# Batch 1's routing steps ahead of the first expert tile, two inverse deviations inside batch 0's scatter, expert numbers packed in words

## The chip, the core and the metric

One core of a Trainium2 chip runs the whole program. The metric is device time in microseconds of one execution. The engines are TensorE (PE, with its weight loads listed as PEld and its sequencer as PEldq), VectorE (DVE), ScalarE (ACT), GpSimd (POOL) and SyncE (SP, which only issues DMAs here). Each engine runs its own list of instructions in order and waits on semaphores for the others.

## What is computed

Two batches of 1024 tokens, 128 wide, go through a global attention with a residual, then through a mixture of 8 experts (two chosen per token) with a residual. Cut to what matters:

```python
x = x + tanh(beta * (s + global_influence + softmax(s @ W_J.T @ s.T * scale) @ s))   # s from layernorm(x)
xn = layernorm(x).reshape(-1, 128)                      # 2 x 1024 tokens
scores = softmax(xn @ gate_w.T)                         # 8 experts
top_scores, sel = top_k(scores, 2)
h = silu(xn_sorted @ w1[e]) * (xn_sorted @ w3[e])       # hidden 256, rows sorted by expert
out = x + sum_k top_scores[k] * (h @ w2[e])
```

## The kernel before, in words

**Groups.** The 16 tiles of 128 tokens form four groups of four tiles; groups 0 and 1 are batch 0, groups 2 and 3 batch 1. For each group the attention result goes through `OT` (transposes back), `tanh_arg` (L656 and L661), `tanh`, `residual`, `stats` (the second layernorm's mean and variance, L609 and L612), `inv_std` on GpSimd (L346 and L347: add epsilon, power -1/2; number 4+g of the trace's eight), `normalise` (L619), `X2` (transposes), `LG` (logits, L1038) and `take_logits` (L676).

**Routing of a batch.** With both groups' logits there, DVE runs `gate_max`, `choose_first` and `choose_second` (L690 to L713: first and second expert of each token). PE's `R` (L1049 to L1054) counts tokens per expert and ranks, DVE's `place` (L735 to L749) makes of it the row ("slot") of each token copy in a table sorted by expert, and `tile_table` (L754 to L759) the expert number of each of the batch's 23 tiles of 128 slots. `gate_values` (L719 to L723) makes the two weights of a token and needs `gate_softmax_exp` from ACT (L503).

**Scatter and tiles.** GpSimd's `scatter(b)` (L399) writes the normed tokens to a DRAM table `xs` with 16 indirect DMAs of 128 rows: 8 tiles of tokens, two copies each. It waits for `slots_ready` of the batch, and the copy's rows for `again_ready`. SP's `load_rows(b)` (L318) then waits for all 16 and loads the table back in three chunks of 4, 6 and 13 tiles. The 46 expert tiles (23 per batch) run as a software pipeline: PE transposes the rows (`slotT`, L1103), ACT and DVE split them into a high and a low part (`slotT_hi` L549, `slotT_lo` L857), PE multiplies with the expert's packed w1 and w3 (`gate_up`, L1118 to L1120), ACT and DVE make the hidden rows (`silu` L545, `hidden` L852), PE transposes and multiplies them with w2 (`hiddenT` L1125, `down` L1133), DVE copies the result out (`evac_y` L862), and GpSimd puts it in the order of tokens with one indirect DMA per tile (`place_outputs`, L409). ACT then loads batch 1's placed rows (L292), and ACT and DVE weight and add them; SP writes the output. Results wait for GpSimd in 26 places.

**What sets the order.** Each engine's order is written by hand. PE's last attention matmuls are followed by the lists `EARLY`, `MIDDLE` and `LATE`, which say which of `OT`, `X2`, `LG` and `R` come before the first tile, inside the start of it, and behind tile 0 or 2. GpSimd runs `scatter(0)`, `inv_std(6)`, `inv_std(7)`, `scatter(1)`, then `place_outputs` of both batches:

```python
            scatter(0)
            inv_std(GROUPS + 2)
            inv_std(GROUPS + 3)
            scatter(1)
            for b in range(NB):
                place_outputs(b)
```

So GpSimd has 32 scatters and 46 placements in one row. The expert of a tile is a PE register: `experts_of` (L1095) reads six of the table at the start and then one more in each tile, six tiles ahead.

Of the kernel before, what the change touches and what calls it, by code (L numbers as in the profile page):

```python
# [18 lines left out]
E = 8  # L19
# [24 lines left out]
QUAD = 4  # L44
AHEAD = 6
PEELED = 2 * QUAD
# [4 lines left out]
C_ID, C_TRI, C_DESC, C_LT, C_DEST, C_EMPTY, C_J = 0, 128, 256, 264, 328, 344, 344 + ST  # L51
C_COLS = C_J + ST


def constants():

    c = np.zeros((P, C_COLS), np.float32)
    c[:, C_ID:C_ID + P] = np.eye(P)
    c[:, C_TRI:C_TRI + P] = np.triu(np.ones((P, P)), 1)
    c[:, C_DESC:C_DESC + E] = np.arange(E, 0, -1)  # L60
    c[:, C_LT:C_LT + E * E] = np.tril(np.ones((E, E)), -1).reshape(-1)


    k, t = np.arange(K)[None, :, None], np.arange(NT)[None, None, :]
    c[:, C_DEST:C_DEST + K * NT] = (ST * P + k * N + np.arange(P)[:, None, None] * NT + t).reshape(P, K * NT)
    c[:, C_EMPTY:C_EMPTY + ST] = np.arange(ST) * P + np.arange(P)[:, None]
    c[:, C_J:C_J + ST] = np.arange(ST)
    return c
# [12 lines left out]

EARLY = [("OT", 3), ("X2", 2), ("LG", 2)]
MIDDLE = [("X2", 3)]
LATE = {0: [("LG", 3)], 2: [("R", 1)]}
ORDER = (START + [use for i in range(TILES) for use in BEFORE.get(i, []) + AFTER.get(i, [])] + EARLY + MIDDLE +
         [use for t in sorted(LATE) for use in LATE[t]])

# [19 lines left out]
def build(nc, x, wpack, cst, w13, w2, xs, placed, out):  # L107
    ctx = ExitStack()
    with ctx:
# [67 lines left out]
        gb_row = gb[0:1, :, :].rearrange("p b d -> p (b d)")  # L177
        cmpj = gb_row[:, 0:ST * E].rearrange("p (j e) -> p j e", e=E)
        tabf = gb_row[:, ST * E:ST * (E + 1)]
        prod = meanb[:].rearrange("p (k t e) -> p k t e", k=K, e=E)  # L180
# [149 lines left out]
        def _(pool):  # L330
# [59 lines left out]

            def scatter(b):

                pool.wait_ge(slots_ready, b + 1)
                pool.wait_ge(xs_zeroed[b], 16)
                for t in range(NT):
# [48 lines left out]
        def _(act):  # L444
# [79 lines left out]
            for i in range(TILES):  # L524
# [37 lines left out]
            silu(0, 0)  # L562
            for kind, n in MIDDLE:
                evacuate(kind, n)
            slotT_hi(2, 0)
            copy_again(3)
            for t in range(PEELED):
                if t >= 1:
                    evac_hT(t - 1, (t - 1) % 2)
                silu(t + 1, (t + 1) % 2)  # L570
                slotT_hi(t + 3, (t + 3) % 2)
                for kind, n in LATE.get(t, []):
                    evacuate(kind, n)
            with act.Fori(PEELED // QUAD, SLOT_TILES // QUAD - 1) as r:
# [22 lines left out]
        def _(dve):  # L597
# [274 lines left out]
            slotT_lo(1, 1)  # L872
            normalise(GROUPS + 3)
            slotT_lo(2, 0)
            hidden(0, 0)
            for t in range(PEELED):
                if t >= 2:
                    evac_y(t - 2, t % 2, t - 2)
                hidden(t + 1, (t + 1) % 2)
                slotT_lo(t + 3, (t + 1) % 2)  # L880
                for kind, n in LATE.get(t, []):
                    evacuate(kind, n)
                    if kind == "R":
                        tile_table(n)
                if t == 1:
                    choose_second()

# [40 lines left out]
        def _(pe):  # L928
# [163 lines left out]

            def experts_of(first, n):

                _, e = nc.values_load_multi_w_load_instructions(  # L1095
                    tab[0:1, bass.ds(first, n)], engines=[mybir.EngineType.PE], min_val=0, max_val=E - 1,
                    skip_runtime_bounds_check_because="the table is cut off at the last expert")
                return e

# [98 lines left out]
```

## Time and profile before

| what | value |
|---|---|
| median of 3 runs (lowest, highest) | 217.09 us (215.93 to 218.36) |
| the profiled execution | 215.84 us |
| its span in the trace | 214.0 us |
| mean granted TensorE clock | 0.924 |
| PE busy | 174.0 us, 81% |
| DVE busy | 136.9 us, 64% |
| ACT busy | 102.3 us, 48% |
| POOL busy | 118.1 us, 55% |

Times in the trace count from the start of the span. The shares are averages over stages that differ: attention until about 98 us, then the change to the experts, the expert tiles from about 111 to 197 us, and the end.

### The profile page before, as it was taken

How to read it: one execution, taken by the hardware profiler on the slowest of the kernel's cores; microseconds unless marked ns; L12 is line 12 of the kernel's file. 1: busy time of each engine (PE TensorE's matmuls, PEld its weight loads, DVE VectorE, ACT ScalarE, POOL GpSimd, SP SyncE). 2: the span in 40 equal slices, each digit the busy share in tenths (PEclk: the TensorE clock that was granted, in tenths of full speed). 3: DMA queues.
4: the chain of work that ended last, by engine and by line, in shares of the span. 5: the costliest groups of instructions: out<-in, count | busy, mean ns of one | idle time of the engine just before them, and what ended most of it. 6: DMA issues, size and time to landing. Idle time of an engine off the chain costs nothing.

```text
span 214.0 us, 3599 instructions
## 1 busy us (share of the span) xinstructions
PE 174.0 (81%) x1071; PEld 138.8 (65%) x1071; DVE 136.9 (64%) x408; ACT 102.3 (48%) x254; POOL 118.1 (55%) x137
## 2 busy tenths in 40 slices
PE   8579759999989599998079799999999999995000
PEld 3248547999977399896056677777777777883000
DVE  2977989755769987786344974455444555497224
ACT  2144648456566453661127345555555555565022
POOL 1686904692228602777620057777777777777700
PEclk9999999999999969999956969999999999999555
DMA  6999990101000000111190001115811127123263
GB/s 223 373 250 157 161 170 13 49 5 49 0 0 3 2 0 0 58 56 51 38 277 9 0 25 52 62 49 153 232 60 53 51 66 237 56 74 100 74 186 122
DMA packets 19760, 19.23 MB, mean 90 GB/s; under 512 B 1856, under 2 KB 16832, under 8 KB 19616
## 3 DMA queue, kind: packets, MB, share of 16 engines
q1 hardware_dynamic: 15872, 12.37, 25.0%
q0 software_dynamic: 2496, 5.13, 7.5%
q10 hardware_dynamic: 1376, 1.52, 2.2%
q8 instruction: 10, 0.16, 0.3%
q14 instruction: 6, 0.05, 0.1%
HBM read 9.80 MB, written 9.21 MB: 89 GB/s over the span
## 4 chain that ended last, share of the span: by engine, by line
PE 54%; DVE 18%; POOL 13%; issue 6%; DMA 5%; ACT 2%; POOLq 1%; ACTq 0%; DVEq 0%
PE S L1133 11%; POOL xs L399 7%; DVE x_normed L619 6%; PE S L1120 5%; PE S L1118 4%; PE S L1119 4%; POOL placed L409 4%; PE PT L1125 4%; PE PT L1003 3%; PE PT L1103 2%; PE MI L937 2%; PE MI L938 2%; PE MI L939 2%; DVE pT_lo L651 2%; PE S L937 2%
## 5 line engine op out<-in xcount | busy, mean ns | idle before, releaser
L409 POOL DMA_INDIRECT placed<-probs_and_stage,output_rows x46 | 44.1, 958 | 14.0 <-issue 12.2
L852 DVE TENSOR_TENSOR x_normed_T<-x_normed_T,S 128x256 f32<-128x256 f32 x46 | 19.3, 420 | 30.5 <-ACT x_normed_T L545 30.4
L1133 PE MATMUL S<-w_rows,probs_and_stage 128*128 x184 | 32.5, 300 | 1.4 <-ACT probs_and_stage L553 1.1
L1133 PEld LDWEIGHTS S<-w_rows,probs_and_stage 128*128 128x128 f32 x184 | 24.5, 193 | 13.6 <-issue 13.1
L399 POOL DMA_INDIRECT xs<-x_normed,slots x16 | 15.8, 986 | 29.4 <-DVE slots L749 25.2
L553 ACT COPY probs_and_stage<-PT 128x256 f32<-128x256 f32 x46 | 17.2, 374 | 22.8 <-PE PT L1125 22.8
L651 DVE TENSOR_TENSOR pT_lo<-PT,pT_hi 128x512 fp32r<-128x512 f32 x32 | 20.5, 681 | 8.0 <-ACT pT_hi L477 7.9
L477 ACT CAST pT_hi<-PT 128x512 fp32r<-128x512 f32 x32 | 17.4, 591 | 16.7 <-PE PT L1003 16.7
L545 ACT ACTIVATE x_normed_T<-S 128x256 f32<-128x256 f32 x46 | 17.7, 384 | 15.1 <-PE S L1120 15.0
L1118 PE MATMUL S<-w_hi,e_hi 128*128 x46 | 22.8, 497 | 0.0
L644 DVE TENSOR_REDUCE neg_max<-S 128x1 f32<-128x1024 f32 x16 | 19.5, 1217 | 1.5 <-PE S L939 1.3
L470 ACT ACTIVATE probs_and_stage<-S,neg_max 128x1024 f32<-128x1024 f32 x16 | 18.1, 1130 | 4.7 <-DVE neg_max L644 4.7
L1003 PE MATMUL PT<-constants,probs_and_stage 128*128 128x128 f32 x128 | 18.1, 286 | 1.6 <-DVE pT_lo L651 1.3
L1120 PE MATMUL S<-w_lo,e_hi 128*128 x46 | 19.0, 414 | 0.0
L1119 PE MATMUL S<-w_hi,e_lo 128*128 x46 | 18.7, 407 | 0.0
L937 PE MATMUL MI<-pT_hi,v_hi 128*128 128x256 f32 x64 | 18.5, 289 | 0.1
L938 PE MATMUL MI<-pT_lo,v_hi 128*128 128x256 f32 x64 | 18.1, 283 | 0.0
L939 PE MATMUL MI<-pT_hi,v_lo 128*128 128x256 f32 x64 | 18.1, 283 | 0.0
L1003 PEld LDWEIGHTS PT<-constants,probs_and_stage 128*128 128x128 f32 x128 | 14.9, 147 | 4.7 <-ACT probs_and_stage L470 3.3
L1125 PE MATMUL PT<-constants,x_normed_T 128*128 128x128 f32 x92 | 17.8, 276 | 0.0
L619 DVE TENSOR_SCALAR x_normed<-x_tokens,mean_var,rstd 128x128 f32<-128x128 f32 x32 | 14.1, 503 | 3.6 <-POOL rstd L347 3.5
L945 PE MATMUL MI<-constants,x_normed 128*128 128x128 f32 x32 | 6.0, 319 | 11.4 <-DVE x_normed L619 11.4
(126 smaller groups left out, 385.5 us busy)
## 6 DMA issues: line engine op xcount, KB each, us to landing
xs<-zero SPq DMA_DIRECT2D x2, 1483.5 KB, 22.9
probs_and_stage<-w SPq DMA_DIRECT2D x8, 256.0 KB, 6.0
pT_lo<-xs SPq DMA_DIRECT2D x2, 838.5 KB, 6.5
w_rows<-w SPq DMA_DIRECT2D x1, 1024.0 KB, 8.9
s_tokens<-placed SPq DMA_DIRECT2D x4, 256.0 KB, 4.1
out<-x_tokens SPq DMA_DIRECT2D x8, 128.0 KB
sT_hi<-placed ACTq DMA_DIRECT2D x4, 256.0 KB, 3.8
pT_lo<-xs SPq DMA_DIRECT2D x2, 387.0 KB, 4.1
```

The lines of the kernel that those rows point to most:

```text
L399: nc.gpsimd.indirect_dma_start(xs[b][:, :], bass.IndirectOffsetOnAxis(ap=slots[:, b, k, t:t + 1], axis=0), src, None).then_inc(scattered[b ...
L409: nc.gpsimd.indirect_dma_start(placed[b][:, :], bass.IndirectOffsetOnAxis(ap=dest[:, i:i + 1], axis=0), y[:, i % Y_PLACES, :], None).then_ ...
L619: ins = nc.vector.tensor_scalar(xn[:, i, 0:D], xt[:, i, :], mv[:, i, 0:1], rstd[:, i:i + 1], ALU.subtract, ALU.mult)
L651: nc.vector.tensor_tensor(pT_lo[part], PT[:, k, :].rearrange("p (c n) -> p c n", c=4), pT_hi[part].bitcast(F32), ALU.subtract).then_inc(pT ...
L937: pe.matmul(dst, w_hi, m_hi, start=start, stop=False)
L938: pe.matmul(dst, w_hi, m_lo, start=False, stop=False)
L1003: ins = pe.transpose(PT[:, k, m * P:(m + 1) * P], probs[:, i % 2, ch * P:(ch + 1) * P], ident)
L1118: pe.matmul(bank, gT_hi[:, u, :], hi, start=True, stop=False)
L1119: pe.matmul(bank, gT_lo[:, u, :], hi, start=False, stop=False)
L1120: pe.matmul(bank, gT_hi[:, u, :], lo, start=False, stop=True).then_inc(gu_full, 1)
L1125: ins = pe.transpose(PT[:, 1, u * H + k * P:u * H + (k + 1) * P], h[:, u, k * P:(k + 1) * P], ident)
L1133: ins = pe.matmul(S[:, 1, u * GW:u * GW + D], hT[:, u, k * P:(k + 1) * P], w2s[:, bass.ds(e, 1), k, :].rearrange("p a n -> p (a n)"), star ...
```

## The change

It does three things. First, `X2(3)`, `LG(3)` and batch 1's `choose_first` and `choose_second` move from among the first tiles to ahead of them; `R(1)` stands behind the first two `slotT`, and `place(1)` on DVE behind the first two `slotT_lo`. `gate_softmax_exp(0)` and `gate_values(0)` move up a little. Second, `inv_std(6)` runs after 10 of the 16 DMAs of `scatter(0)`, and `inv_std(7)` after 14. Third, the expert numbers of eight tiles are packed as octal digits into one word; PE reads three words per batch and takes each digit with a shift and a mask in its registers. The per-tile read of the table is gone.

```diff
-EARLY = [("OT", 3), ("X2", 2), ("LG", 2)]
-MIDDLE = [("X2", 3)]
-LATE = {0: [("LG", 3)], 2: [("R", 1)]}
+EARLY = [("OT", 3), ("X2", 2), ("LG", 2), ("X2", 3), ("LG", 3)]
...
-            def scatter(b):
+            def scatter(b, tokens):
...
-            scatter(0)
+            scatter(0, range(0, 5))
             inv_std(GROUPS + 2)
+            scatter(0, range(5, 7))
             inv_std(GROUPS + 3)
-            scatter(1)
+            scatter(0, range(7, NT))
+            scatter(1, range(NT))
...
             tanh(2)
+            gate_softmax_exp(0)
             evac_oT(3)
...
-                nc.vector.tensor_scalar(tab[:, b * ST:(b + 1) * ST], tabf, float(E - 1), None,
-                                        ALU.min).then_inc(table_ready, 1)
+                link(nc.vector.scalar_tensor_tensor(out=tabf, in0=tabf, scalar=float(E - 1),
+                                                    in1=c[0:1, C_PACK:C_PACK + WORDS * PACK],
+                                                    op0=ALU.min, op1=ALU.mult))
+                link(nc.vector.tensor_reduce(packed, tabf.rearrange("p (w j) -> p w j", j=PACK), AXX, ALU.add))
+                nc.vector.tensor_copy(tab[:, b * WORDS:(b + 1) * WORDS], packed).then_inc(table_ready, 1)
...
+            gate_values(0)
             tanh_arg(3)
-            gate_values(0)
             normalise(GROUPS + 2)
             residual(3)
             stats(GROUPS + 3)
             take_logits(2)
+            normalise(GROUPS + 3)
+            evacuate("LG", 3)
+            choose_second()
             slotT_lo(0, 0)
             slotT_lo(1, 1)
-            normalise(GROUPS + 3)
+            place(1)
             slotT_lo(2, 0)
...
+                if t == 2:
+                    tile_table(1)
...
-            def experts_of(first, n):
+            def experts_of(b):
...
+                return [(words[j // PACK] >> (3 * (j % PACK))) & (E - 1) for j in range(ST)]
...
             slotT(0)
             slotT(1)
+            R(1)
             gate_up(0, 0, ex[0], None)
-            for kind, n in MIDDLE:
-                do(kind, n)
             slotT(2)
...
-                if t + AHEAD == ST:
-                    pe.wait_ge(table_ready, NB)
-                if t + AHEAD < SLOT_TILES:
-                    ex += experts_of(t + AHEAD, 1)
+                if t + QUAD == ST:
+                    ex += experts_of(1)
```

GpSimd, at the end of batch 0's scatter. `xs0` and `xs1` are the tables of batch 0 and 1. Before:

```order
L399 DMA xs0<-x_normed,slots 2944x129
L399 DMA xs0<-x_normed_T,slots 2944x129
L346 TENSOR_SCALAR rstd<-mean_var 128x4
L347 TENSOR_TENSOR rstd<-rstd,minus_half 128x4
L346 TENSOR_SCALAR rstd<-mean_var 128x4
L347 TENSOR_TENSOR rstd<-rstd,minus_half 128x4
L399 DMA xs1<-x_normed,slots 2944x129
```

And now, from the first of the two pairs on:

```order
L347 TENSOR_SCALAR rstd<-mean_var 128x4
L348 TENSOR_TENSOR rstd<-rstd,minus_half 128x4
L401 DMA xs0<-x_normed,slots 2944x129
L401 DMA xs0<-x_normed_T,slots 2944x129
L401 DMA xs0<-x_normed,slots 2944x129
L401 DMA xs0<-x_normed_T,slots 2944x129
L347 TENSOR_SCALAR rstd<-mean_var 128x4
L348 TENSOR_TENSOR rstd<-rstd,minus_half 128x4
L401 DMA xs0<-x_normed,slots 2944x129
L401 DMA xs0<-x_normed_T,slots 2944x129
L401 DMA xs1<-x_normed,slots 2944x129
```

Six of batch 0's sixteen DMAs now stand behind the first pair, and two behind the second.

DVE, around batch 1's placing. `selected_bf` ends the choosing, `slots` ends the placing; `e_lo<-PT` is `slotT_lo`, `x_normed_T` is `hidden`, `probs_and_stage<-S` is `evac_y`. Before:

```order
L713 TENSOR_TENSOR selected_bf<-chosen 128x64
L862 COPY probs_and_stage<-S 128x128
L852 TENSOR_TENSOR x_normed_T<-x_normed_T,S 128x256
L857 TENSOR_TENSOR e_lo<-PT,e_hi 128x128
L735 SCALAR_TENSOR_TENSOR compare<-constants,MI 128x64
L738 TENSOR_REDUCE tiles_of_expert<-compare 128x8
L739 TENSOR_TENSOR compare<-tiles_of_expert,constants 128x64
L741 TENSOR_REDUCE first_tile<-compare 128x8
L742 SCALAR_TENSOR_TENSOR route_rows<-first_tile,MI 128x64
L746 TENSOR_TENSOR mean_bcast<-chosen,route_rows 128x128
L748 TENSOR_REDUCE slots_f<-mean_bcast 128x16
L749 TENSOR_SCALAR slots<-slots_f 128x16
```

And now:

```order
L713 TENSOR_TENSOR selected_bf<-chosen 128x64
L861 TENSOR_TENSOR e_lo<-PT,e_hi 128x128 x2
L735 SCALAR_TENSOR_TENSOR compare<-constants,MI 128x64
L738 TENSOR_REDUCE tiles_of_expert<-compare 128x8
L739 TENSOR_TENSOR compare<-tiles_of_expert,constants 128x64
L741 TENSOR_REDUCE first_tile<-compare 128x8
L742 SCALAR_TENSOR_TENSOR route_rows<-first_tile,MI 128x64
L746 TENSOR_TENSOR mean_bcast<-chosen,route_rows 128x128
L748 TENSOR_REDUCE slots_f<-mean_bcast 128x16
L749 TENSOR_SCALAR slots<-slots_f 128x16
L861 TENSOR_TENSOR e_lo<-PT,e_hi 128x128
L856 TENSOR_TENSOR x_normed_T<-x_normed_T,S 128x256 x2
```

Before, four `hidden` and one `evac_y` had gone ahead of the placing; now no `hidden` has.

PE, one tile of the steady run (`down`, `hiddenT`, `gate_up`, `slotT`). Before:

```order
L1095 TENSOR_LOAD tile_expert
L1133 ISA
L1133 MATMUL S<-w_rows,probs_and_stage 128x128
L1133 ISA
L1133 MATMUL S<-w_rows,probs_and_stage 128x128
L1125 MATMUL PT<-constants,x_normed_T 128x128 x2
L1118 ISA
L1118 MATMUL S<-w_hi,e_hi 128x512
L1119 MATMUL S<-w_hi,e_lo 128x512
L1120 REGISTER_ALU
L1120 MATMUL S<-w_lo,e_hi 128x512
L1103 MATMUL PT<-constants,pT_lo 128x128
```

And now:

```order
L1138 ISA
L1138 MATMUL S<-w_rows,probs_and_stage 128x128
L1138 ISA
L1138 MATMUL S<-w_rows,probs_and_stage 128x128
L1130 MATMUL PT<-constants,x_normed_T 128x128 x2
L1123 REGISTER_ALU x2
L1123 ISA
L1123 MATMUL S<-w_hi,e_hi 128x512
L1124 MATMUL S<-w_hi,e_lo 128x512
L1125 REGISTER_ALU
L1125 MATMUL S<-w_lo,e_hi 128x512
L1108 MATMUL PT<-constants,pT_lo 128x128
```

The read of the table ahead of `down` is gone, and two register operations stand ahead of `gate_up`.

## Rows read from the trace of the kernel before

**Rows 1.** Chain that ended last, at GpSimd's placements: start us, us, what

```profile
189.16 0.96 POOL placed L409
```

**Rows 2.** Timeline of POOL: start us, us, engine, line, operation [idle before <-releaser]

```profile
103.51 0.96 POOL L399 DMA_INDIRECT xs<-x_normed_T,slots  x1 [0.30 <-issue]
...
109.43 1.04 POOL L347 TENSOR_TENSOR rstd<-rstd,minus_half 128x4 f32<-128x4 f32 x1
124.58 1.13 POOL L399 DMA_INDIRECT xs<-x_normed,slots  x1 [14.12 <-DVE slots L749]
...
144.96 0.96 POOL L409 DMA_INDIRECT placed<-probs_and_stage,output_rows  x1 [0.30 <-issue]
...
201.78 0.96 POOL L409 DMA_INDIRECT placed<-probs_and_stage,output_rows  x1 [0.30 <-issue]
```

**Rows 3.** Timeline of DVE from batch 1's first to its second group

```profile
97.00 0.38 DVE L612 BATCH_NORM_AGGREGATE mean_var<-bn_stats 128x2 f32<-128x6 f32 x4
...
100.42 1.12 DVE L661 SCALAR_TENSOR_TENSOR tanh_arg_and_rows<-MI,exp_sums,s_tokens 128x128 f32<-128x128 f32 x4 [1.97 <-issue]
101.46 0.21 DVE L719 TENSOR_REDUCE route_cols<-route_rows 128x8 f32<-128x64 f32 x1
...
102.58 0.17 DVE L723 TENSOR_TENSOR gate_values<-slots_f,route_cols 128x16 f32<-128x16 f32 x1
105.99 1.11 DVE L619 TENSOR_SCALAR x_normed<-x_tokens,mean_var,rstd 128x128 f32<-128x128 f32 x4 [3.23 <-POOL rstd L347]
...
108.64 0.38 DVE L612 BATCH_NORM_AGGREGATE mean_var<-bn_stats 128x2 f32<-128x6 f32 x4
110.92 0.19 DVE L676 COPY logits<-MI 128x32 f32<-128x32 f32 x1 [1.90 <-PE MI L1038]
```

**Rows 4.** DMA issues: kernel's line, count, KB each, median us from issue to landing

```profile
pT_lo<-xs SPq DMA_DIRECT2D x2, 258.0 KB, 2.9
```

**Rows 5.** Timeline of SP: start of the loads of sorted rows

```profile
105.87 41.67 SPq L318 DMA_DIRECT2D pT_lo<-xs  x6
```

**Rows 6.** PE's sequencer at L1095: duration ns min/median/max, first and last start

```profile
L1095 PEldq TENSOR_LOAD <-tile_expert x41: 296/306/1028, 109.3 to 183.4; - x41
```

**Rows 7.** Chain that ended last, the first two slot transposes: start us, us, what

```profile
110.89 0.32 PE PT L1103
...
112.69 0.29 DVE e_lo L857
```

**Rows 8.** Timeline of DVE: batch 0's choosing and placing, then batch 1's placing

```profile
75.95 0.19 DVE L676 COPY logits<-MI 128x32 f32<-128x32 f32 x1 [0.28 <-PE MI L1038]
...
79.01 0.22 DVE L713 TENSOR_TENSOR selected_bf<-chosen 128x64 bf16<-128x64 f32 x1
...
122.19 0.22 DVE L735 SCALAR_TENSOR_TENSOR compare<-constants,MI 128x64 f32<-128x64 f32 x1
...
124.12 0.17 DVE L749 TENSOR_SCALAR slots<-slots_f 128x16 uint32<-128x16 f32 x1
```

**Rows 9.** Timeline of PE: the first matmul of batch 1's R

```profile
121.61 0.19 PE L1049 MATMUL MI<-selected_bf,tri_bf 128*128 128x64 bf16 x1 [1.44 <-DVE selected_bf L713]
```

**Rows 10.** Timeline of PE: gate_up of tiles 8, 40 and 45

```profile
130.79 0.48 PE L1118 MATMUL S<-w_hi,e_hi 128*128 x1
...
184.60 0.47 PE L1118 MATMUL S<-w_hi,e_hi 128*128 x1
...
192.01 0.48 PE L1118 MATMUL S<-w_hi,e_hi 128*128 x1
```

**Rows 11.** Busy time by stretch: us, PE, PEld, DVE, ACT, POOL, PEclk, DMA, GB/s

```profile
108.00:110.00 2.00, 1.23 (x7) 0.99 (x5) 0.99 (x8) 1.20 (x3) 0.81 (x2) 0.50 1.08 286
```

**Rows 12.** Timeline of DVE: the last result copy; and a normalise beside GpSimd

```profile
70.03 3.32 DVE L619 TENSOR_SCALAR x_normed<-x_tokens,mean_var,rstd 128x128 f32<-128x128 f32 x4
...
196.49 0.29 DVE L862 COPY probs_and_stage<-S 128x128 f32<-128x128 f32 x1 [0.92 <-PE S L1133]
```

**Rows 13.** Register operations of gate_up on PE's sequencer, ns min/median/max

```profile
L1120 PEldq ALU_OP  x46: 32/32/42, 112.2 to 191.7; - x46
```

More of the change, by code:

```diff
@@ L44 @@
 QUAD = 4
-AHEAD = 6
+PACK = 8
+WORDS = -(-ST // PACK)
 PEELED = 2 * QUAD
@@ L51 @@
 C_ID, C_TRI, C_DESC, C_LT, C_DEST, C_EMPTY, C_J = 0, 128, 256, 264, 328, 344, 344 + ST
-C_COLS = C_J + ST
+C_PACK = C_J + WORDS * PACK
+C_COLS = C_PACK + WORDS * PACK
 def constants():
@@ L66, in constants @@
     c[:, C_EMPTY:C_EMPTY + ST] = np.arange(ST) * P + np.arange(P)[:, None]
-    c[:, C_J:C_J + ST] = np.arange(ST)
+    c[:, C_J:C_J + WORDS * PACK] = np.arange(WORDS * PACK)
+    c[:, C_PACK:C_PACK + ST] = float(E) ** (np.arange(ST) % PACK)
     return c
@@ L80 @@
          12: 2 * [("AV", 2)], 13: 2 * [("AV", 2)], 14: 2 * [("AV", 3)], 15: 6 * [("AV", 3)]}
-EARLY = [("OT", 3), ("X2", 2), ("LG", 2)]
-MIDDLE = [("X2", 3)]
-LATE = {0: [("LG", 3)], 2: [("R", 1)]}
-ORDER = (START + [use for i in range(TILES) for use in BEFORE.get(i, []) + AFTER.get(i, [])] + EARLY + MIDDLE +
-         [use for t in sorted(LATE) for use in LATE[t]])
+EARLY = [("OT", 3), ("X2", 2), ("LG", 2), ("X2", 3), ("LG", 3)]
+ORDER = (START + [use for i in range(TILES) for use in BEFORE.get(i, []) + AFTER.get(i, [])] + EARLY + [("R", 1)])
 def banks():
@@ L177, in build @@
         gb_row = gb[0:1, :, :].rearrange("p b d -> p (b d)")
-        cmpj = gb_row[:, 0:ST * E].rearrange("p (j e) -> p j e", e=E)
-        tabf = gb_row[:, ST * E:ST * (E + 1)]
+        cmpj = gb_row[:, 0:WORDS * PACK * E].rearrange("p (j e) -> p j e", e=E)
+        tabf = gb_row[:, WORDS * PACK * E:WORDS * PACK * (E + 1)]
+        packed = gb_row[:, WORDS * PACK * (E + 1):WORDS * PACK * (E + 1) + WORDS]
         prod = meanb[:].rearrange("p (k t e) -> p k t e", k=K, e=E)
@@ L389, in residual @@
                                         ALU.add).then_inc(x1_ready, 1)
-            def scatter(b):
-                pool.wait_ge(slots_ready, b + 1)
-                pool.wait_ge(xs_zeroed[b], 16)
-                for t in range(NT):
+            def scatter(b, tokens):
+                if tokens.start == 0:
+                    pool.wait_ge(slots_ready, b + 1)
+                    pool.wait_ge(xs_zeroed[b], 16)
+                for t in tokens:
                     pool.wait_ge(again_ready, GB * b + t // GT + 1)
@@ L571, in _ @@
                 slotT_hi(t + 3, (t + 3) % 2)
-                for kind, n in LATE.get(t, []):
-                    evacuate(kind, n)
             with act.Fori(PEELED // QUAD, SLOT_TILES // QUAD - 1) as r:
@@ L754, in tile_table @@
                 link(nc.vector.tensor_tensor(ends[:], base[:], tiles_e[:], ALU.add))
-                link(nc.vector.tensor_tensor(cmpj, ends[0:1, :].unsqueeze(1).to_broadcast([1, ST, E]),
-                                             c[0:1, C_J:C_J + ST].unsqueeze(2).to_broadcast([1, ST, E]), ALU.is_le))
+                j = c[0:1, C_J:C_J + WORDS * PACK].unsqueeze(2)
+                link(nc.vector.tensor_tensor(cmpj, ends[0:1, :].unsqueeze(1).to_broadcast([1, WORDS * PACK, E]),
+                                             j.to_broadcast([1, WORDS * PACK, E]), ALU.is_le))
                 link(nc.vector.tensor_reduce(tabf, cmpj, AXX, ALU.add))
-                nc.vector.tensor_scalar(tab[:, b * ST:(b + 1) * ST], tabf, float(E - 1), None,
-                                        ALU.min).then_inc(table_ready, 1)
+                link(nc.vector.scalar_tensor_tensor(out=tabf, in0=tabf, scalar=float(E - 1),
[3 more added lines that the diff above has]
+                nc.vector.tensor_copy(tab[:, b * WORDS:(b + 1) * WORDS], packed).then_inc(table_ready, 1)
             def combine(t):
@@ L880, in _ @@
                 slotT_lo(t + 3, (t + 1) % 2)
[L881 to L886, printed above, removed]
+                if t == 2:
+                    tile_table(1)
             def loop(first, end, first_place):
@@ L1090, in _ @@
                     do(kind, n)
-            def experts_of(first, n):
[L1095 to L1098, printed above, removed]
+            def experts_of(b):
+                pe.wait_ge(table_ready, b + 1)
+                _, words = nc.values_load_multi_w_load_instructions(
+                    tab[0:1, bass.ds(b * WORDS, WORDS)], engines=[mybir.EngineType.PE], min_val=0,
+                    max_val=E ** PACK - 1,
+                    skip_runtime_bounds_check_because="each octal digit is cut off at the last expert")
+                return [(words[j // PACK] >> (3 * (j % PACK))) & (E - 1) for j in range(ST)]
             def slotT(t):
@@ L1143, in _ @@
             rows_there(0)
-            pe.wait_ge(table_ready, 1)
-            ex = list(experts_of(0, AHEAD))
+            ex = experts_of(0)
             slotT(0)
             slotT(1)
+            R(1)
             gate_up(0, 0, ex[0], None)
-            for kind, n in MIDDLE:
-                do(kind, n)
             slotT(2)
             for t in range(SLOT_TILES):
-                if t + AHEAD == ST:
-                    pe.wait_ge(table_ready, NB)
-                if t + AHEAD < SLOT_TILES:
-                    ex += experts_of(t + AHEAD, 1)
+                if t + QUAD == ST:
+                    ex += experts_of(1)
                 if t >= 2:
@@ L1166, in _ @@
                     slotT(t + 3)
-                for kind, n in LATE.get(t, []):
-                    do(kind, n)
             down(SLOT_TILES - 2, 0, ex[-2], SLOT_TILES - 3)
```

4 lines of the change are left out of this document (1 added, 3 removed).

## The prediction

> **What bounds the kernel now.** I read the chain of waits first. Its last part is GpSimd: one placement at 189.16 and from there one behind the other to the end [rows 1]. The chain hides how long this has been so, because it goes over to TensorE as soon as GpSimd has waited 0.01 us for a result. The timeline of POOL shows it. The first of batch 1's scatters starts at 124.58, the first placement at 144.96 and the last at 201.78 [rows 2]: 16 scatters in 20.38 us and 45 placements in 56.82 us, which is 1.263 us each, 0.96 of work and 0.30 between two. So from 124.58 to 202.74 GpSimd never rests, and all that follows (2.2 us for the last placement to land, batch 1's load, sum and output) takes 214.0 - 202.74 = 11.3 us. Ahead of it GpSimd had waited 14.12 us for batch 1's slots from DVE [rows 2]. The end is therefore set by the moment at which `slots` of batch 1 is written, 124.29 [rows 8], and not by TensorE, though that is 81% busy: its last result is copied out at 196.78 [rows 12], 5 us before GpSimd comes to it.
>
> **The change, part by part.**
>
> Batch 0's scatter is cut open. Its last DMA starts at 103.51 [rows 2], so its 10th ends at 103.51 - 6 x 1.263 + 0.96 = 96.89. `inv_std(6)` then waits for the statistics, ready at 97.38 [rows 3]. A pair takes 1.45 us: statistics at 109.02 [rows 3], power done at 110.47 [rows 2]. So it is done at 98.83, and four DMAs run from 99.13 to 103.88.
>
> DVE meanwhile has two more operations in `tile_table(0)`, and `gate_values(0)` ahead of `tanh_arg(3)`. DVE was free from 98.45 to 100.42 [rows 3]; the two operations (some 0.4 us) and the five of `gate_values` (101.46 to 102.75, 1.29 us) end at about 100.15, inside that idle time, so they cost nothing. Were that cover gone, they would cost 1.7 us here. `tanh_arg(3)` ends at 101.54. `normalise(6)` follows without the 3.23 us of waiting [rows 3], and ends at 102.65 where it ended at 107.10. From there to the next statistics took 1.92 us (107.10 to 109.02), which gives 104.6. GpSimd is free at 103.9, waits 0.7 us for them, finishes `inv_std(7)` at 106.05, and the last two DMAs run from 106.35 to 108.57. So batch 0's scatter ends 4.1 us later than before (104.47).
>
> The rows follow it. SP's load started at 105.87 [rows 5], 1.40 us after the last scatter; now at 109.97. The first chunk takes 2.9 us [rows 4], so 112.9. Then PE reads the packed words, three registers: between 0.30 us (one) and 1.03 us (six) [rows 6], I take 0.6. The first slot transpose comes at 113.7 instead of 110.8. Its bounds: 113.3 with the short read, and 115.0 if the whole 5.0 us from SP's start to the first transpose of before [rows 5, 7] are kept, though `LG(2)` lay in them.
>
> Batch 1's routing runs beside this. `normalise(7)` needs `inv_std(7)`, 106.05, and ends at 107.2. From the end of a normalise to the logits' copy it took 3.82 us (107.10 to 110.92 [rows 3]), at half the granted clock [rows 11]; batch 0's choosing took 3.28 us from copy to `selected_bf` [rows 8]. That gives 111.0 and 114.3. PE pauses twice for about 2 us around here, as in the run of before, so I take the half clock again; at the full one it would be 1.1 us less, 113.2, and then the rows are what comes last.
>
> DVE's `slotT_lo(0)` now stands behind the choosing, and starts at 114.5: rows and routing come together. From the first transpose to the end of the second `slotT_lo` took 2.1 us [rows 7], here 115.9. `R(1)` lies on PE behind the second transpose. Its first matmul came 0.58 us before `place` [rows 9, 8]; at half clock it is up to 1.2: `place(1)` starts at 116.0 to 116.5. It lasts 2.10 us (122.19 to 124.29 [rows 8]), and GpSimd follows 0.29 us later: 118.4 to 118.9, I take 118.7. **That is 5.9 us before 124.58**, and the wait of GpSimd falls from 14 us to 10. The bounds are 118.0 (short read, full clock) and 120.4 (rows at 115.0, half clock).
>
> From there GpSimd has 16 x 1.263 + 46 x 1.263 - 0.30 = 78.0 us to run, as before. It does so if the results are there. `hidden(0)` now waits on DVE behind `place(1)`, so tile 0 is ready at about 119.2, tile 2's `gate_up` starts at about 119.8, and `tile_table(1)`, six operations, puts some 1.7 us into DVE at tile 2: tile 3 at about 122.5. The tiles then cost what PE needs. From tile 8 to 40 one took (184.60 - 130.79) / 32 = 1.68 us, and from 40 to 45, where no table is read any more, (192.01 - 184.60) / 5 = 1.48 us [rows 10]. The read lasts 306 ns [rows 6] ahead of `down`; 0.20 us of it shows. In its place stand two register operations of 32 ns [rows 13], so I take 1.55. Tile 45 is at 122.5 + 42 x 1.55 = 187.6, and its copy ends 4.8 us later (192.01 to 196.78), at 192.4. GpSimd wants it at 195.6. PE's gain of 5 us is thus needed to keep up, and brings nothing beyond that. The other waits have room: batch 1's rows are scattered by 138.6 and back some 6 us later, and PE needs them at tile 20, near 149; the 26 places come free in time, since GpSimd is further ahead than before.
>
> The sum: 5.9 us off, with the last 11.3 us as they were. The profiled execution took 215.84 us, so it would take 209.9. That execution is 1.25 us below the median of the runs shown, 217.09, against which I predict: 211.2 us. With the bounds of the start, 4.2 to 6.6 us off, it is 210.5 to 212.9.
>
> **Rivals.**
>
> *TensorE takes the end over.* If dropping the read gives nothing, because the register operations or another wait take its place, a tile stays at 1.68 us: the last copy ends at 122.5 + 42 x 1.68 + 4.8 = 197.9, the last placement 1.3 us later at 199.1, and 3.6 us are gained: 213.5. For it: the added operations stand behind the wait for `hidden`, where the sequencer can't run ahead. Against: the last five tiles show what a tile costs without the read. The point from which PE decides is 1.63 us.
>
> *Slower: the tiles themselves get dearer.* From (201.5 - 4.8 - 122.5) / 42 = 1.77 us per tile on, the later start is not won back. If shift and mask stood bare ahead of each `gate_up` with ten times their own length, as the read does with a value that comes from memory, a tile would be at 1.85, the end at 206.3 and the time 3.5 us longer: 220.6. Nothing in the rows asks for that, but no row shows a matmul address made from a mask either.
>
> *DVE and GpSimd get in each other's way.* Both normalises now run beside GpSimd's DMAs; before they ran while it waited. Beside GpSimd's tensor operations one such group took 3.32 us instead of 1.11 [rows 3, 12]. Twice 2.2 us more, both on the path to the slots, would leave 5.9 - 4.2 = 1.7 us: 215.4. For it speaks that row, and against it that the statistics at 97.00, beside DMAs, took 0.38 us as they did at 108.64 with GpSimd idle [rows 3]. The range of this price is nothing to 4.4 us; I take nothing for the sum, since the DMAs hold GpSimd for descriptors and not for tiles of data. The Trainium skill (DMA: Bandwidth & Descriptors, "SWDGE vs HWDGE vs iDMA") says that GpSimd writes its descriptors into SBUF and that a two-port DVE operation locks it out meanwhile. By it each normalise would hold up a DMA by up to its own 1.1 us, and the sum would be 3.7 to 4.8 us instead of 5.9; no row here shows a normalise beside an indirect DMA.
>
> *The change doesn't do what it says.* `place(1)` still stands behind the first rows. If these landed 6 us later than I work out, slots would be as late as before and the time 217. Nothing speaks for so much.
>
> **Chances.** The forecast 0.66, TensorE 0.15, the collision 0.11, dearer tiles 0.04, no change 0.04. A measurement of this kernel can tell about 1% from no change, here 2.2 us. Faster by more: the forecast, TensorE and half of the collision, 0.86. Within 1%: the other half, no change, and a little of the dearer tiles, 0.10. Slower: 0.04. The range goes from 208.8 (6.6 us off, and a run on the low side, as the profiled one was) to 214.9, which takes in TensorE's case and part of the collision.
>
> **What would show it.** On POOL: batch 1's first scatter near 118.7 after a wait of about 10 us, and no gap from there on; `rstd` pairs at about 97.4 and 104.7. On DVE: `tanh_arg(3)` still at 100.4, `normalise(6)` at 101.5, `place(1)` from 116 to 118.6. On PE: first slot transpose at 113.7, tiles at about 1.55 us, no read within them. I am wrong if GpSimd waits for results between placements (TensorE's case), if a normalise takes over 1.5 us (the collision), or if the tail from the last placement is not 11.3 us.

## The result and the profile after

| | before | changed |
|---|---|---|
| median | 217.42 us (215.93 to 218.36, 4 runs) | 211.78 us (209.27 to 212.66, 4 runs) |
| ratio | | 0.9713, 95% interval 0.966 to 0.9766 |
| profiled execution, span | 215.84, 214.0 us | 211.52, 209.7 us |
| start of batch 0's first scatter (called T0 below) | 84.07 | 85.75 |

The change makes the kernel 2.9% faster; 5.9 us were predicted. Between the two medians it is 5.6 us, and 6.2 by the ratio, which leaves out one slow run of the changed kernel. The two profiled executions are only 4.3 us apart, because the changed one came to T0 1.68 us later, in a part of the program that the change leaves alone (last section). I therefore compare the traces by their time after T0, that is, each time less its own trace's T0.

The timeline of POOL in the changed kernel answers to [rows 2] and [rows 3]:

```profile
97.39 1.17 POOL L401 DMA_INDIRECT xs<-x_normed_T,slots  x1 [0.31 <-issue]
99.15 0.43 POOL L347 TENSOR_SCALAR rstd<-mean_var 128x4 f32<-128x4 f32 x1 [0.59 <-DVE mean_var L612]
...
106.08 0.23 POOL L347 TENSOR_SCALAR rstd<-mean_var 128x4 f32<-128x4 f32 x1 [0.17 <-DVE mean_var L612]
...
109.09 0.96 POOL L401 DMA_INDIRECT xs<-x_normed_T,slots  x1 [0.30 <-issue]
120.38 0.96 POOL L401 DMA_INDIRECT xs<-x_normed,slots  x1 [10.33 <-DVE slots L749]
...
140.58 0.96 POOL L411 DMA_INDIRECT placed<-probs_and_stage,output_rows  x1 [0.30 <-issue]
...
197.48 0.96 POOL L411 DMA_INDIRECT placed<-probs_and_stage,output_rows  x1 [0.30 <-issue]
```

GpSimd's wait for batch 1's slots is 10.33 us instead of 14.12. After T0, batch 0's last scatter starts at 23.34 (before 19.44), batch 1's first at 34.63 (before 40.51), the last placement at 111.73 (before 117.71). From batch 1's first scatter to the last placement it is 77.10 us, before 77.20: the whole row of 62 DMAs moved as one block, by 5.9 us. What follows the last placement is as long as before, 209.7 - 198.44 = 11.3 us.

DVE, the first lines answering to [rows 3], the last two to [rows 8]:

```profile
101.50 0.17 DVE L723 TENSOR_TENSOR gate_values<-slots_f,route_cols 128x16 f32<-128x16 f32 x1
101.71 0.18 DVE L656 RECIPROCAL exp_sums<-exp_sums 128x4 f32<-128x4 f32 x1
101.92 1.13 DVE L661 SCALAR_TENSOR_TENSOR tanh_arg_and_rows<-MI,exp_sums,s_tokens 128x128 f32<-128x128 f32 x4
102.96 1.11 DVE L619 TENSOR_SCALAR x_normed<-x_tokens,mean_var,rstd 128x128 f32<-128x128 f32 x4
...
107.47 1.34 DVE L619 TENSOR_SCALAR x_normed<-x_tokens,mean_var,rstd 128x128 f32<-128x128 f32 x4 [0.66 <-POOL rstd L348]
112.64 0.19 DVE L676 COPY logits<-MI 128x32 f32<-128x32 f32 x1 [3.83 <-PE MI L1041]
...
118.01 0.21 DVE L735 SCALAR_TENSOR_TENSOR compare<-constants,MI 128x64 f32<-128x64 f32 x1
...
119.92 0.17 DVE L749 TENSOR_SCALAR slots<-slots_f 128x16 uint32<-128x16 f32 x1
```

The 1.97 us of idle time ahead of `tanh_arg(3)` are full now, and it still starts where it did (16.17 after T0, before 16.35). `normalise(6)`, at 102.96, runs beside two indirect DMAs and takes 1.11 us, as it did with GpSimd idle; `normalise(7)`, at 107.47, takes 1.34.

PE's sequencer reads the three packed words once per batch (answers to [rows 6]). Below it, from the timeline of PE, `gate_up` of tiles 18 to 20 (answers to [rows 10]), and from that of DVE the last result copy (answers to [rows 12]):

```profile
L1099 PEldq TENSOR_LOAD <-tile_experts_packed x2: 785/877/969, 114.8 to 148.2; - x2
```

```profile
146.08 0.48 PE L1123 MATMUL S<-w_hi,e_hi 128*128 x1
...
147.56 0.48 PE L1123 MATMUL S<-w_hi,e_hi 128*128 x1
...
149.95 0.48 PE L1123 MATMUL S<-w_hi,e_hi 128*128 x1
```

```profile
191.85 0.29 DVE L866 COPY probs_and_stage<-S 128x128 f32<-128x128 f32 x1 [0.97 <-PE S L1138]
```

A tile takes 1.48 us where nothing else happens, and 2.39 at the second word read; on average it is 1.53 us from tile 8 to 40, where it was 1.68. The last result is copied out 106.38 us after T0 (112.70 in the kernel before), and GpSimd takes it 5.35 us later.

### The profile page after: what moved, and what is told of

Its sections match the earlier page's. It is cut to its first block, busy times and chain, and to the rows that moved or that the text cites. A ratio compares the mean times of both kernels' runs of the same rounds, so it can differ in the third digit from the quotient of the medians.

```text
span 209.7 us, 3648 instructions
## 1 busy us (share of the span) xinstructions
PE 169.4 (81%) x1071; PEld 139.5 (67%) x1071; DVE 138.0 (66%) x412; ACT 102.5 (49%) x254; POOL 118.6 (57%) x137
## 3 DMA queue, kind: packets, MB, share of 16 engines
q10 hardware_dynamic: 1376, 1.53, 2.3%
## 4 chain that ended last, share of the span: by engine, by line
PE 58%; DVE 22%; DMA 7%; issue 4%; POOL 4%; ACT 2%; POOLq 1%; ACTq 0%; DVEq 0%; SPq 0%
PE S L1138 9%; DVE x_normed L619 5%; PE S L1123 5%; PE S L1125 5%; PE S L1124 5%; PE PT L1006 5%; PE PT L1130 4%; PE MI L940 3%; DVE pT_lo L651 3%; PE PT L1108 3%; PE MI L941 3%; PE MI L942 3%; DVE neg_max L644 3%; PE S L940 2%; PE S L941 2%
## 5 line engine op out<-in xcount | busy, mean ns | idle before, releaser
L1138 PE MATMUL S<-w_rows,probs_and_stage 128*128 x184 | 29.3, 282 | 1.8 <-ACT probs_and_stage L558 1.1
L1138 PEld LDWEIGHTS S<-w_rows,probs_and_stage 128*128 128x128 f32 x184 | 24.0, 190 | 6.1 <-issue 3.5
L1006 PE MATMUL PT<-constants,probs_and_stage 128*128 128x128 f32 x128 | 18.8, 294 | 1.6 <-DVE pT_lo L651 1.3
L1006 PEld LDWEIGHTS PT<-constants,probs_and_stage 128*128 128x128 f32 x128 | 15.8, 153 | 5.2 <-ACT probs_and_stage L474 3.0
L1108 PE MATMUL PT<-constants,pT_lo 128*128 128x128 f32 x46 | 13.2, 287 | 4.3 <-issue 3.3
L554 ACT CAST e_hi<-PT 128x128 fp32r<-128x128 f32 x46 | 12.0, 261 | 6.9 <-PE PT L1108 6.9
```

What stands on the lines that cost most here:

```text
L1006: ins = pe.transpose(PT[:, k, m * P:(m + 1) * P], probs[:, i % 2, ch * P:(ch + 1) * P], ident)
L1138: ins = pe.matmul(S[:, 1, u * GW:u * GW + D], hT[:, u, k * P:(k + 1) * P], w2s[:, bass.ds(e, 1), k, :].rearrange("p a n -> p (a n)"), star ...
```

## The experiments

Each was timed in five rounds beside the kernel before. Single runs of one kernel spread by 1 to 5.5 us, so small differences are read from the traces. This table, worked out from their timelines, gives times in us after T0, starts but for the result copy, which is given by its end:

| kernel | ratio to before (95%) | batch 0's last scatter | batch 1's first | last result copied | last placement |
|---|---|---|---|---|---|
| before | 1 | 19.44 | 40.51 | 112.70 | 117.71 |
| changed | 0.9713 (0.966 to 0.9766) | 23.34 | 34.63 | 106.38 | 111.73 |
| x1_read_per_tile | 0.975 (0.9685 to 0.9815) | 23.17 | 34.50 | 111.61 | 112.31 |
| x2_pack_only | 1.0009 (0.9968 to 1.0049) | 19.45 | 40.52 | 107.45 | 117.73 |
| x3_no_split | 0.9899 (0.9841 to 0.9958) | 19.43 | 38.75 | 110.61 | 115.98 |
| x4_split_only | 1.0241 (1.0167 to 1.0316) | 24.82 | 46.90 | 119.10 | 124.07 |
| x5_pool_pause | 0.9817 (0.9752 to 0.9882) | 23.35 | 34.50 | 106.31 | 114.50 |
| x6_place_first | 0.9692 (0.9636 to 0.9747) | 23.34 | 33.35 | 108.51 | 110.56 |
| x7_warm | 0.9729 (0.9668 to 0.979) | 23.36 | 34.06 | 105.37 | 111.21 |
| x8_place_first_warm | 0.9626 (0.9568 to 0.9685) | 23.35 | 32.01 | 106.41 | 109.08 |
| x9_read_place_warm | 0.9776 (0.9712 to 0.9841) | 23.17 | 32.96 | 113.11 | 113.82 |
| x10_gate_back | 0.97 (0.9619 to 0.9781) | 24.54 | 35.86 | 107.68 | 112.87 |

Two things can be read from it at once. In the nine kernels in which GpSimd isn't paused and waits for no result, the last placement starts 77.0 to 77.2 us after batch 1's first scatter, whether that starts at 32.0 or at 46.9. And the spans of the traces differ by more than this table does, for what follows the last placement isn't fixed: it was 11.3 us before and after the change, but 10.8 in x10 and 12.2 in x5. In the chains of these traces the load of batch 1's placed rows took 3.4 us in x10, 4.3 in the changed kernel and 5.1 in x5; why, no run shows.

### Does GpSimd's row set the end?

The changed kernel with a pause in that row:

```diff
+            pause = sb("pause", [P, GT])
+            for _ in range(2):
+                link(nc.gpsimd.tensor_tensor(pause[:], mhalf[:], mhalf[:], ALU.mult))
+                link(nc.gpsimd.tensor_tensor(pause[:], pause[:], mhalf[:], ALU.pow))
             for b in range(NB):
                 place_outputs(b)
```

> The changed kernel with two pairs of small GpSimd operations (product and power on a scratch tile, some 1.4 us a pair) between batch 1's scatter and the first placement. They compute nothing that is used. My theory, GpSimd sets the end without a gap from batch 1's first scatter on: slower than the changed kernel by just what they last, 2.5 to 3 us. Rival 'TensorE or the results set it': 0.

The timeline of POOL in x5_pool_pause at the pause and at its end:

```profile
137.43 0.95 POOL L401 DMA_INDIRECT xs<-tanh_arg_and_rows,slots  x1 [0.30 <-issue]
138.41 0.21 POOL L446 TENSOR_TENSOR pause<-minus_half 128x4 f32<-128x4 f32 x1
...
140.09 1.01 POOL L447 TENSOR_TENSOR pause<-pause,minus_half 128x4 f32<-128x4 f32 x1
141.38 1.04 POOL L411 DMA_INDIRECT placed<-probs_and_stage,output_rows  x1 [0.29 <-POOL pause L447]
...
198.49 0.96 POOL L411 DMA_INDIRECT placed<-probs_and_stage,output_rows  x1 [0.30 <-issue]
```

The step from scatter to placement is 3.95 us instead of 1.27, so the pause is worth 2.7. TensorE didn't move (last result 106.31 against 106.38), the last placement came 2.77 us later, and the time is 0.9817 of before against 0.9713, 2.3 us more (the two intervals just overlap). GpSimd's row sets the end, and TensorE does not.

### What is the packing worth?

Alone, in the kernel before (the packing on DVE, as in the change, is left out here):

```diff
-            pe.wait_ge(table_ready, 1)
-            ex = list(experts_of(0, AHEAD))
+            ex = experts_of(0)
...
-                if t + AHEAD == ST:
-                    pe.wait_ge(table_ready, NB)
-                if t + AHEAD < SLOT_TILES:
-                    ex += experts_of(t + AHEAD, 1)
+                if t + QUAD == ST:
+                    ex += experts_of(1)
```

> The kernel before with packed expert numbers alone. My theory: TensorE's tiles fall from 1.68 to 1.48 us and GpSimd, which sets the end, starts batch 1's scatter at most 0.5 to 0.9 us earlier (three reads fewer ahead of R): 0 to 1 us faster than before. Rival 'TensorE sets the end': 5 us faster.

The last result comes 5.25 us earlier (107.45 instead of 112.70) and the time is the same: 1.0009. In x2_pack_only, by its timelines, GpSimd waits just as long for the slots, and DVE has the last result 10 us before GpSimd comes to it:

```profile
124.49 1.14 POOL L403 DMA_INDIRECT xs<-x_normed,slots  x1 [14.11 <-DVE slots L753]
...
201.70 0.96 POOL L413 DMA_INDIRECT placed<-probs_and_stage,output_rows  x1 [0.30 <-issue]
```

```profile
191.14 0.29 DVE L870 COPY probs_and_stage<-S 128x128 f32<-128x128 f32 x1 [0.97 <-PE S L1143]
```

The 0.5 to 0.9 us that I expected from the reads ahead of `R` were not there. And with the packing left out of the changed kernel, x1_read_per_tile, the reverse of that diff with the unpacked table:

> The changed kernel with one table read per tile again, all else as changed. My theory: GpSimd sets the end and TensorE has 5.3 us to spare (last result 192.14, taken at 197.48). A read shows with 0.20 us per tile in some 40 tiles, 8 us less two word reads of 0.9, so TensorE passes GpSimd by 1 to 2 us: 1 to 3 us slower than the changed kernel, 3 to 5 us faster than before. Rival 'the packing is the gain': as slow as before. Rival 'the packing is idle': as fast as the changed kernel, 5.9 us below before.

Timeline of POOL in x1_read_per_tile, near the end:

```profile
188.15 0.96 POOL L411 DMA_INDIRECT placed<-probs_and_stage,output_rows  x1 [0.37 <-DVE probs_and_stage L862]
189.68 0.96 POOL L411 DMA_INDIRECT placed<-probs_and_stage,output_rows  x1 [0.57 <-DVE probs_and_stage L862]
...
196.44 1.04 POOL L411 DMA_INDIRECT placed<-probs_and_stage,output_rows  x1 [0.30 <-issue]
```

Waits above the usual 0.30 us appear, on DVE's result copies, and add up to about 0.8 us. The last placement is 0.58 us later than in the changed kernel, and the ratios don't tell the two apart; I had expected 1 to 3 us. I had set the reads at 8 us (0.20 per tile) less two word reads; they were 5.2 us (111.61 against 106.38), just what TensorE had to spare. From tile 8 to 40 a tile takes 1.68 us in x1 and 1.53 in the changed kernel, so a read shows with 0.15 us. So it was near the edge, and the packing's worth should grow as soon as GpSimd starts earlier. x9_read_place_warm puts the reads into the faster kernel x8 (below):

> The faster kernel x8_place_first_warm with one table read per tile instead of the packed words. x1_read_per_tile lost only 0.6 us in the trace, because its last result came 0.7 us before GpSimd wanted to issue its last placement. My theory: the reads cost TensorE 5 us over the run wherever they stand; x8's last result came at 106.4 us after batch 0's first scatter, so now at 111.6, where GpSimd would want it at 109.1: last placement near 112, 2.5 to 3 us slower than x8. Rival 'the reads hide here too': 0 to 1 us.

```profile
184.47 0.96 POOL L411 DMA_INDIRECT placed<-probs_and_stage,output_rows  x1 [0.75 <-DVE probs_and_stage L862]
186.20 0.96 POOL L411 DMA_INDIRECT placed<-probs_and_stage,output_rows  x1 [0.78 <-DVE probs_and_stage L862]
188.33 0.96 POOL L411 DMA_INDIRECT placed<-probs_and_stage,output_rows  x1 [1.18 <-DVE probs_and_stage L862]
```

This is the timeline of POOL in x9. GpSimd now waits longer than usual in eight places, about 3.8 us in all, and the last placement is 4.7 us later than in x8. Of these 0.95 were already there at batch 1's first scatter, and they don't belong to the reads within the tiles: in this execution of x9 the granted clock fell to 0.50 ahead of batch 1's logits, though the idle matmuls were there, and in that of x8 it did not (busy time by stretch, x9 and then x8, columns as in [rows 11]):

```profile
104.00:106.00 2.00, 2.00 (x6) 0.69 (x5) 1.34 (x4) 0.00 (x0) 1.50 (x3) 0.50 0.00 0
```

```profile
104.00:106.00 2.00, 2.00 (x15) 1.29 (x15) 0.71 (x7) 0.26 (x2) 1.54 (x4) 1.00 0.10 33
```

By the timelines of PE, `X2(3)` started 23.99 us after T0 in x9 and 23.13 in x8. The time is 0.9776 against 0.9626, about 3.3 us where I had expected 2.5 to 3, and here the intervals stand apart. The packing alone gives nothing in the kernel before, 0.6 us in the changed kernel (by the trace) and about 3 us in the next one.

### What do the cut of the scatter and the order of the routing give?

The changed kernel without the cut:

```diff
-            scatter(0, range(0, 5))
+            scatter(0, range(NT))
             inv_std(GROUPS + 2)
-            scatter(0, range(5, 7))
             inv_std(GROUPS + 3)
-            scatter(0, range(7, NT))
             scatter(1, range(NT))
```

> The changed kernel with batch 0's scatter in one piece and both inverse deviations behind it. My theory: the routing of batch 1 then ends later, normalise(7) near 111, choosing done near 119, slots near 123.5: about 1 us faster than before, 5 us slower than the changed kernel. Rival 'the cut of the scatter only delays the rows by 4 us and the order of the routing is the gain': 3 us or more faster than the changed kernel.

The kernel before with the cut alone (the same lines, the other way):

> The kernel before with batch 0's scatter cut open for the two inverse deviations, nothing else. My theory: batch 0's rows land 4 us later, the first slot transpose comes 2.5 to 3 us later, and batch 1's slots still stand behind tile 2: 2 to 3 us slower than before. Rival 'each part brings its share': 1 to 3 us faster than before.

Timeline of POOL, x3_no_split and then x4_split_only, batch 1's first scatter:

```profile
123.88 1.10 POOL L401 DMA_INDIRECT xs<-x_normed,slots  x1 [12.42 <-DVE slots L747]
```

```profile
130.92 1.00 POOL L400 DMA_INDIRECT xs<-x_normed,slots  x1 [21.12 <-DVE slots L752]
```

The order without the cut brings 1.8 us (38.75 against 40.51) and 1.0% of the time; x3 has the packing too, which brought nothing in x2. The cut without the order costs 6.4 us (46.90) and 2.4%. Together they bring 5.9 us. Neither alone is the gain: the cut makes the routing's input early and batch 0's rows late, so it pays only once the placing no longer stands behind the tiles that need those rows. My price for x4 was too low, 2 to 3 us. Batch 0's scatter ended 5.4 us later there, not 4.1, and x10_gate_back shows why. It is the changed kernel with `gate_values(0)` behind `tanh_arg(3)` and its exponential behind `evac_oT(3)` again:

```diff
             tanh(2)
-            gate_softmax_exp(0)
             evac_oT(3)
...
+            gate_softmax_exp(0)
             tanh(3)
...
+            tanh_arg(3)
             gate_values(0)
-            tanh_arg(3)
             normalise(GROUPS + 2)
```

> The changed kernel with gate_softmax_exp(0) and gate_values(0) where they stood before. My theory: gate_values' 1.3 us then stands between tanh_arg(3) and normalise(6), so that statistics(7), batch 0's last two DMAs, its rows and batch 1's slots all come 1.3 to 1.5 us later, and the time rises by that; it also accounts for half of what x4_split_only lost beyond my 2 to 3 us. Rival 'GpSimd's wait of 10 us takes it up': 0.

DVE in x10_gate_back, by its timeline:

```profile
101.82 1.13 DVE L661 SCALAR_TENSOR_TENSOR tanh_arg_and_rows<-MI,exp_sums,s_tokens 128x128 f32<-128x128 f32 x4 [1.21 <-issue]
102.86 0.21 DVE L719 TENSOR_REDUCE route_cols<-route_rows 128x8 f32<-128x64 f32 x1
103.99 0.17 DVE L723 TENSOR_TENSOR gate_values<-slots_f,route_cols 128x16 f32<-128x16 f32 x1
104.20 1.12 DVE L619 TENSOR_SCALAR x_normed<-x_tokens,mean_var,rstd 128x128 f32<-128x128 f32 x4
```

The idle time ahead of `tanh_arg(3)` is back, `gate_values` stands on the path, and scatter, slots and last placement come 1.20, 1.23 and 1.14 us later. The time doesn't resolve that: 0.97, interval 0.9619 to 0.9781.

The rest of x4's loss lies behind the rows. Its first slot transpose comes 4.9 us later than before (31.52 against 26.67 after T0), where I had 2.5 to 3, and from there to the end of the choosing it takes 12.3 us instead of 10.7. TensorE stood idle for 8.88 us ahead of that transpose. By busy time its granted clock was 0.50 until 126 in x4, whereas in the kernel before it had begun to rise by 118; `LG(3)` took 1.71 us instead of 0.95. No run shows what the clock alone costs there. Timeline of PE, x4_split_only and then the kernel before:

```profile
121.47 1.71 PE L1041 MATMUL MI<-w_packed,x_normed_T 128*128 128x8 f32 x8
```

```profile
116.66 0.95 PE L1038 MATMUL MI<-w_packed,x_normed_T 128*128 128x8 f32 x8
```

### What is left in the 10 us?

`R(1)` and `place(1)` ahead of batch 0's first slot transposes:

```diff
             choose_second()
+            place(1)
             slotT_lo(0, 0)
             slotT_lo(1, 1)
-            place(1)
             slotT_lo(2, 0)
...
                     keep_busy(STAY_WARM)
+            R(1)
...
             slotT(1)
-            R(1)
             gate_up(0, 0, ex[0], None)
```

> The changed kernel with R(1) on TensorE ahead of the first slot transpose and place(1) on DVE ahead of the first slotT_lo. My theory: slots come at about 119.1 on the clock of the changed kernel's trace instead of 120.1, tile 0's hidden rows 2.5 us later, which TensorE's 5.3 us cover: 1 us faster than the changed kernel. Rival 'the tiles' late start costs': 1 to 2 us slower.

Batch 1's first scatter is 1.28 us earlier and the last placement 1.17 us; the last result comes 2.1 us later, and GpSimd takes it 2.05 us after it is there. The time, 0.9692, can't be told from the changed kernel's. Now TensorE kept awake with idle matmuls instead (x7_warm), and then both together (x8_place_first_warm):

```diff
                 if kind == "OT":
                     keep_busy(STAY_WARM)
+                if (kind, n) == ("LG", 2):
+                    keep_busy(9)
+                if (kind, n) == ("X2", 3):
+                    keep_busy(2)
+                if (kind, n) == ("LG", 3):
+                    keep_busy(14)
```

> The changed kernel with 9, 2 and 14 idle matmuls on TensorE behind LG(2), X2(3) and LG(3), which keep it busy through its waits; they compute nothing that is used. My theory: the granted clock stays at 1.0, X2(3) and LG(3) take 1.3 us less, but the rows then come last, so that slots come 0.6 to 0.9 us earlier, and the time falls by that. Rival 'the clock doesn't matter here': 0.

> Both: R(1) and place(1) first, and the idle matmuls. My theory: choosing ends 1.3 us earlier and nothing of batch 0's rows stands ahead of the placing, slots near 117.3 on the clock of the changed kernel's trace: 2.8 us faster than the changed kernel, near 208.5. Rival 'TensorE or the rows take over': 1 us or less.

Busy time by stretch, the changed kernel and then x7_warm (columns as in [rows 11]):

```profile
110.00:112.00 2.00, 1.25 (x6) 1.28 (x7) 0.00 (x0) 0.59 (x1) 0.05 (x1) 0.50 0.10 33
```

```profile
110.00:112.00 2.00, 1.91 (x13) 1.40 (x14) 0.74 (x4) 0.00 (x0) 0.00 (x0) 1.00 0.10 33
```

The granted clock stays at its upper level (2.4 GHz) in this execution. In the timelines of PE, `LG(3)` takes 1.85 us in the changed kernel and 1.03 in x7:

```profile
110.75 1.85 PE L1041 MATMUL MI<-w_packed,x_normed_T 128*128 128x8 f32 x8 [0.77 <-ACT x_normed_T L495]
```

```profile
110.09 1.03 PE L1041 MATMUL MI<-w_packed,x_normed_T 128*128 128x8 f32 x8 [0.34 <-ACT x_normed_T L495]
```

The choosing ends 1.26 us earlier after T0 (28.91 against 30.17), but the slots only 0.56 us, because the rows are what comes last. They were so in the changed kernel already: there DVE had ended the choosing and waited 0.73 us for ACT's high part of the first rows, and in x7 it waits 1.57 us (timeline of DVE, the changed kernel and then x7_warm):

```profile
116.65 0.29 DVE L861 TENSOR_TENSOR e_lo<-PT,e_hi 128x128 fp32r<-128x128 f32 x1 [0.73 <-ACT e_hi L554]
```

```profile
116.00 0.29 DVE L861 TENSOR_TENSOR e_lo<-PT,e_hi 128x128 fp32r<-128x128 f32 x1 [1.57 <-ACT e_hi L554]
```

0.56 us is too little for the timing (0.9729). With the rows out of the way as well, x8, it is all of it and more: batch 1's first scatter comes 2.62 us earlier than in the changed kernel, the last placement 2.65, and the ratio is 0.9626, with an interval that just touches the changed kernel's. The median was 209.59 us beside 218.45 for the kernel before. Timeline of POOL in x8_place_first_warm:

```profile
116.00 0.96 POOL L401 DMA_INDIRECT xs<-x_normed,slots  x1 [7.70 <-DVE slots L749]
...
193.07 0.95 POOL L411 DMA_INDIRECT placed<-probs_and_stage,output_rows  x1 [0.30 <-issue]
```

GpSimd still waits 7.70 us there.

## Why the prediction was right

It named GpSimd's unbroken row as what sets the end, and the moment of `slots` as what sets the row. Both hold: x5 shows the first, and x2 and the constant 77.0 to 77.2 us from batch 1's first scatter to the last placement the second. Its times, less T0, beside the trace's:

| step | predicted | measured |
|---|---|---|
| start of batch 0's last scatter | 23.5 | 23.34 |
| first slot transpose | 29.6 | 30.11 |
| choosing done | 30.2 | 30.17 |
| start of `place(1)` | 31.9 to 32.4 | 32.26 |
| batch 1's first scatter | 34.6 | 34.63 |
| last result copied | 108.3 | 106.38 |
| last placement (GpSimd wants the last result) | 111.5 | 111.73 |

That 34.6 came out to a few hundredths is luck: the steps ahead of it were given to half a us, and the first slot transpose came 0.5 us late. It is luck too that the 11.3 us at the end were the same in both profiled executions, as the experiments show them between 10.8 and 12.2.

Point by point. *`gate_values` in idle time at no cost*: right, and worth 1.2 us where the cover is missing (x10). *Cutting the scatter costs batch 0's rows 4.1 us*: 3.9. *Half clock in the logits of group 3*: right, `LG(3)` took 1.85 us; x7 and x8 show what it costs, and that it costs little while the rows come last. *The read of three words 0.6 us*: it was 0.97 and 0.79, a term that was too small by 0.4. It wasn't hidden behind the choosing: the rows came last, by the 0.73 us that DVE waited for them, and pushed `place(1)` into the upper half of its range. *A tile at 1.55 us with the register operations*: 1.48 in most, as in the last five tiles of the kernel before, and 1.53 on average with the second word read; shift and mask cost nothing that shows. *The last result at 108.3*: I had it 1.9 us too late. Tile 3's `gate_up` started 37.2 us after T0 where I had 38.4, and 42 tiles at 1.53 make up the rest. *TensorE's gain is needed to keep up*: right but tighter than I had it. I gave 195.6 against 192.4 with it and called TensorE the bound without it, 2.3 us later; without it (x1) the last placement came 0.6 us later. I had x1's last result 2.2 us too late (113.8 against 111.61): tile 3 by 1.2 us, and 42 tiles at 1.68 us where they took 1.66.

The rivals. TensorE taking the end over didn't happen, since a tile became cheaper, not just equal. The collision of DVE and GpSimd didn't either: 1.11 and 1.34 us for the two normalises, 0.23 more in all instead of up to 4.4. Beside `normalise(7)` the DMA at 107.63 took 1.15 us instead of 0.96, but others with no normalise beside them took as long (1.17 at 97.39, and 1.13 at 124.58 in the kernel before), and what stretches one no run shows. By the Trainium skill (DMA: Bandwidth & Descriptors, "SWDGE vs HWDGE vs iDMA") a two-port DVE operation locks GpSimd out of writing descriptors; the trace shows 0.96 us for both DMAs (102.42 and 103.69) next to `normalise(6)`, so there it cost nothing that can be seen. No run asked whether these normalises use two ports at all.

Two prices of rivals were worked out wrongly, without touching the forecast. Two register operations of 32 ns at ten times their length are 0.64 us and put a tile at 2.12 us, not at 1.85. And with 4.4 us for the collision 1.5 us are left, not 1.7. The low end of the range was given as 208.8, where 6.6 us off and a low run give 209.2.

The median came out at 211.78, 0.6 us above the 211.2, while the ratio applied to 217.09 gives 210.9: both lie within the spread of this kernel's runs.

## What to carry to other kernels

If an engine issues a row of work of fixed length to the very end, ask when that row can start; what other engines gain meanwhile is only slack, though it decides how far the next step can go. Two edits can each be worth little or negative and be the gain together: here one makes an input early and another late, and only the new order uses the first without paying for the second. A small operation fits for free where the trace shows its engine idle for a reason that doesn't move.

## What the runs showed that I had not expected

The profiled executions come to T0 at different times, though the order of the engines' work is the same up to there: 83.99 (x5, x8), 84.07 (before), 85.56 (x6), 85.75 (changed), and once 82.78 (x9). In the changed kernel's timeline TensorE waits 2.15 us for `e_lo` ahead of the two matmuls at 29.33, and by busy time the granted clock from 30 to 32 was 0.50; in the kernel before the same wait is 2.16 us and the clock stays at 1.00 (kernel before first):

```profile
29.22 1.12 PE L956 MATMUL MI<-x_normed_T,w_packed 128*128 128x512 f32 x2 [2.16 <-DVE e_lo L631]
```

```profile
30.00:32.00 2.00, 2.00 (x16) 1.73 (x15) 1.10 (x3) 1.61 (x4) 0.00 (x0) 1.00 1.03 202
```

```profile
29.33 2.07 PE L959 MATMUL MI<-x_normed_T,w_packed 128*128 128x512 f32 x2 [2.15 <-DVE e_lo L631]
```

```profile
30.00:32.00 2.00, 2.00 (x6) 1.04 (x5) 0.41 (x1) 0.56 (x1) 0.00 (x0) 0.50 1.03 201
```

The two matmuls take 2.07 us instead of 1.12, and by 35 us into the trace these two executions are 1.8 us apart, and 1.7 from there to T0. So equal waits ended at either level of the clock. This place alone doesn't account for the times of T0, though: by busy time in the same stretch x1_read_per_tile fell to 0.50 there and reached T0 at 84.13, and x7_warm stayed at 1.00 and reached it at 85.53. What else decides stays open. Filling the wait was not tried.
